# Four graph layers on one core: the reset-gated product in three f32r parts, a relation product per graph, and a new order list

### What is the reference?

```python
# layer 0: three gated steps, h starts as x
for _ in range(3):
    a  = adj @ h                                   # used as incoming and as outgoing sum
    av = concat([a, a])
    z  = sigmoid(lin(av, w3) + lin(h, u3))
    r  = sigmoid(lin(av, w4) + lin(h, u3))
    hv = tanh(lin(av, w5) + lin(r * h, u5))        # r * h: the reset-gated state
    h  = (1 - z) * h + z * hv
x = layernorm(x + h)
# layer 1: a relation per graph
q, k, v = x @ Wq.T, x @ Wk.T, x @ Wv.T
rel = adj.T * (q @ k.T)
rel = rel / norm(rel, axis=2)
x = layernorm(x + rel @ v)
# layer 2: attention with 8 heads, masked by adj; o = softmax(q k.T) @ v, then w_proj
o = attention(x) @ w_proj + b_proj
x = layernorm(x + o + layernorm(o) * ln_gamma + ln_beta)
# layer 3: graph attention, e from leaky_relu(s1 + s2) * adj, softmax
h = x @ W
x = layernorm(x + elu(softmax(e) @ h + beta * h))
```

### What does the change do?

`gate_v` takes the reset-gated state `rh` in a high and a low f32r part: ScalarE casts the high part and GpSimd subtracts for the low one, into the buffers `hh` and `hl`, which are free at that point. `relate` multiplies each graph with itself only, 64 by 64, in f32 instead of three f32r parts; GpSimd adds the two parts of `yT` for it, and VectorE no longer makes the low part of `tT`. `mix1` multiplies by graph on 64 partitions. `attend` alternates the two graphs of a pair from one product to the next. The order list is rewritten: scores 2 and the neighbours' product of step 2 move to the end of the turn, and other chunks change places. `parts3`, which `gate_v` now calls, stands in the code above.

```diff
 ORDER = [
-    ("B", "scores", 2, 1), ("A", "neighbours", 2, 1), ("B", "scores", 3, 1), ("A", "gate_u", 2, 1),
-    ("B", "softmax", 0, 1), ("A", "gate_r", 2, 1), ("A", "gate_z", 2, 1), ("C", "turn_att", 0, 1),
-    ("A", "gate_w", 2, 1), ("A", "gate_v", 2, 1), ("B", "softmax", 1, 1), ("C", "mix3", 0, 1),
-    ("B", "turn_probs", 0, 1), ("A", "update", 2, 1), ("A", "turn_h", 2, 1), ("C", "elu", 0, 1),
-    ("B", "attend", 0, 1), ("B", "divide", 0, 1), ("A", "turn_x", 0, 0), ("A", "neighbours", 0, 0), ("P", "prep_gates", 0, 0),
-    ("A", "stats_x", 0, 1), ("C", "stats", 2, 1), ("C", "turn_c", 0, 0), ("A", "gate_u", 0, 0),
-    ("A", "gate_r", 0, 0), ("A", "normalise_x", 0, 1), ("A", "gate_z", 0, 0), ("B", "turn_y", 0, 0),
-    ("C", "normalise", 2, 1), ("C", "project", 0, 0), ("C", "stats", 0, 0), ("A", "gate_w", 0, 0),
-    ("A", "gate_v", 0, 0), ("P", "prep_b", 0, 0), ("A", "update", 0, 0), ("B", "products_t", 0, 0), ("C", "residual2", 0, 0),
-    ("A", "turn_h", 0, 0), ("P", "prep_b_low", 0, 0), ("B", "products_v", 0, 0), ("B", "relate", 0, 0), ("C", "stats", 1, 0),
-    ("A", "neighbours", 1, 0), ("B", "mix1", 0, 0), ("C", "normalise", 1, 0), ("B", "residual1", 0, 0),
-    ("A", "gate_u", 1, 0), ("B", "stats_y", 0, 0), ("A", "gate_r", 1, 0), ("C", "turn_c", 1, 0),
-    ("B", "normalise_y", 0, 0), ("A", "gate_z", 1, 0), ("P", "prep_c", 0, 0), ("C", "products_s", 0, 0), ("B", "turn_y", 1, 0),
-    ("A", "gate_w", 1, 0), ("C", "products_s2", 0, 0), ("B", "product_q", 0, 0), ("B", "product_k", 0, 0),
-    ("B", "product_v", 0, 0), ("A", "gate_v", 1, 0), ("C", "logits3", 0, 0), ("B", "scores", 0, 0),
-    ("A", "update", 1, 0), ("C", "products_h", 0, 0), ("B", "scores", 1, 0), ("C", "softmax3", 0, 0),
-    ("A", "turn_h", 1, 0), ("P", "prep_done", 0, 0),
+    ("B", "scores", 3, 1), ("A", "gate_u", 2, 1), ("C", "turn_att", 0, 1), ("B", "softmax", 0, 1),
+    ("A", "gate_r", 2, 1), ("A", "gate_z", 2, 1), ("A", "gate_w", 2, 1), ("A", "gate_v", 2, 1),
+    ("C", "mix3", 0, 1), ("B", "softmax", 1, 1), ("A", "update", 2, 1), ("B", "turn_probs", 0, 1),
+    ("A", "turn_h", 2, 1), ("A", "stats_x", 0, 1), ("A", "turn_x", 0, 0), ("A", "neighbours", 0, 0),
+    ("P", "prep_gates", 0, 0), ("C", "elu", 0, 1), ("A", "normalise_x", 0, 1), ("B", "attend", 0, 1),
+    ("B", "divide", 0, 1), ("A", "gate_u", 0, 0), ("A", "gate_r", 0, 0), ("A", "gate_z", 0, 0),
+    ("C", "stats", 2, 1), ("C", "turn_c", 0, 0), ("A", "gate_w", 0, 0), ("B", "turn_y", 0, 0),
+    ("A", "gate_v", 0, 0), ("P", "prep_b", 0, 0), ("C", "normalise", 2, 1), ("A", "update", 0, 0),
+    ("C", "project", 0, 0), ("C", "stats", 0, 0), ("B", "products_t", 0, 0), ("B", "products_v", 0, 0),
+    ("A", "turn_h", 0, 0), ("P", "prep_b_low", 0, 0), ("C", "residual2", 0, 0), ("B", "relate", 0, 0),
+    ("A", "neighbours", 1, 0), ("B", "mix1", 0, 0), ("B", "residual1", 0, 0), ("B", "stats_y", 0, 0),
+    ("A", "gate_u", 1, 0), ("A", "gate_r", 1, 0), ("B", "normalise_y", 0, 0), ("A", "gate_z", 1, 0),
+    ("P", "prep_c", 0, 0), ("C", "stats", 1, 0), ("A", "gate_w", 1, 0), ("C", "normalise", 1, 0),
+    ("B", "turn_y", 1, 0), ("A", "gate_v", 1, 0), ("C", "turn_c", 1, 0), ("B", "product_q", 0, 0),
+    ("C", "products_s", 0, 0), ("B", "product_k", 0, 0), ("A", "update", 1, 0), ("C", "products_s2", 0, 0),
+    ("A", "turn_h", 1, 0), ("P", "prep_done", 0, 0), ("C", "logits3", 0, 0), ("B", "product_v", 0, 0),
+    ("A", "neighbours", 2, 0), ("C", "products_h", 0, 0), ("C", "softmax3", 0, 0), ("B", "scores", 0, 0),
+    ("B", "scores", 1, 0), ("B", "scores", 2, 0),
...
-        u5t = sb("u5t", [P, H, D])
+        u5h, u5l = sb("u5h", [P, H, D], F32R), sb("u5l", [P, H, D], F32R)
...
-        rh = tr
+        rh, rhh, rhl = tr, hh, hl
...
-        tTh, tTl = sb("tTh", [P, H, GT], F32R), sb("tTl", [P, H, GT], F32R)
+        yT, tT = sb("yT", [P, H, GT]), sb("tT", [P, H, GT])
...
-        relw, relsq = rel[:, 0, :, :], rel[:, 1, :, :]
+        relw, relsq = rel[:, 0, :, 0:N], rel[:, 1, :, 0:N]
...
+            def gate_r(g, step):
+                for f in range(H):
+                    pool.wait_ge(rhh_ready.s, rhh_ready.at(g, step * H + f + 1))
+                    nc.gpsimd.tensor_tensor(rhl[:, f, :], rh[:, f, :], rhh[:, f, :].bitcast(F32), ALU.subtract
+                                            ).then_inc(rhl_ready.s, 1)
+
...
+            def turn_y(g, n):
+                for f in range(H):
+                    pool.wait_ge(yTh_ready.s, yTh_ready.at(g, f + 1))
+                    pool.wait_ge(yTl_ready.s, yTl_ready.at(g, f + 1))
+                    if not first(g):
+                        pool.wait_ge(rel_ready.s, rel_ready.at(g - 1, 2))
+                    nc.gpsimd.tensor_tensor(yT[:, f, :], yTh[:, f, :].bitcast(F32), yTl[:, f, :].bitcast(F32), ALU.add
+                                            ).then_inc(yT_whole.s, 1)
+
             def mix1(g, n):
-                pool.wait_ge(norm2_copied.s, norm2_copied.at(g, 1))
+                pool.wait_ge(norm2_copied.s, norm2_copied.at(g, 2))
...
             def gate_v(g, step):
                 k = H * step
-                gate_weights(g, step, 6, 4)
-                for f in range(H):
-                    cols = slice(f * P, (f + 1) * P)
-                    dst = psA[:, f, :]
-                    for c in range(H):
-                        if f == 0:
-                            pe.wait_ge(rh_ready.s, rh_ready.at(g, k + c + 1))
-                        last = nc.tensor.matmul(dst, u5t[:, c, cols], rh[:, c, :], start=False, stop=(c == H - 1))
-                    last.then_inc(v_ready.s, 1)
+                gate_weights(g, step, 6, 5)
+                for f in range(H):
+                    parts3(psA[:, f, :], u5h, u5l, rhh, rhl, slice(f * P, (f + 1) * P), False, True,
+                           arrival=(rhh_ready, rhl_ready, g, k) if f == 0 else None).then_inc(v_ready.s, 1)
 
...
             def relate(g, n):
 
-                pe.wait_ge(tTh_ready.s, tTh_ready.at(g, H))
-                pe.wait_ge(tTl_ready.s, tTl_ready.at(g, H))
-                for t in range(T):
-                    cols = slice(t * P, (t + 1) * P)
-                    n = 0
+                pe.wait_ge(tT_copied.s, tT_copied.at(g, H))
+                pe.wait_ge(yT_whole.s, yT_whole.at(g, H))
+                for t in range(T):
                     for c in range(H):
-                        for y_, t_ in ((yTh, tTh), (yTh, tTl), (yTl, tTh)):
-                            last = nc.tensor.matmul(tok(pair1)[:, t, 0:P], y_[:, c, cols], t_[:, c, cols],
-                                                    start=n == 0, stop=n == 3 * H - 1)
-                            n += 1
+                        for b in range(2):
+                            cols = slice(t * P + b * N, t * P + (b + 1) * N)
+                            last = nc.tensor.matmul(tok(pair1)[b * N:(b + 1) * N, t, 0:N], yT[:, c, cols], tT[:, c, cols],
+                                                    start=c == 0, stop=c == H - 1)
                     if t % 2 == 1:
                         last.then_inc(rel_ready.s, 1)
 
             def mix1(g, n):
-                for k in range(2):
-                    pe.wait_ge(v1_copied.s, v1_copied.at(g, 2))
-                    pe.wait_ge(relw_ready.s, relw_ready.at(g, k + 1))
-                    for t in (2 * k, 2 * k + 1):
-                        last = nc.tensor.matmul(tok(pair0)[:, t, :], relw[:, t, :], v1[:, t, :], start=True, stop=True)
-                    last.then_inc(mix1_ready.s, 1)
-                for t in range(T):
-                    pe.wait_ge(relsq_ready.s, relsq_ready.at(g, t // 2 + 1))
-                    last = nc.tensor.matmul(pair1[:, 0, t:t + 1], relsq[:, t, :], ones_col[:, :], start=True, stop=True)
-                last.then_inc(norm2_ready.s, 1)
+
+                pe.wait_ge(v1_copied.s, v1_copied.at(g, 2))
+                pe.wait_ge(relw_ready.s, relw_ready.at(g, 2))
+                pe.sem_inc(passed_pe.s, 1)
+                for half in range(2):
+                    for j in range(2):
+                        for b in (half, 1 - half):
+                            t = 2 * ((b + half) % 2) + j
+                            rows = slice(b * N, (b + 1) * N)
+                            last = nc.tensor.matmul(tok(pair0)[rows, t, :], relw[rows, t, :], v1[rows, t, :],
+                                                    start=True, stop=True)
+                            if half == 1 and j == 1:
+                                last.then_inc(mix1_ready.s, 1)
+                pe.wait_ge(relsq_ready.s, relsq_ready.at(g, 2))
+                pe.sem_inc(passed_pe.s, 1)
+                for t in range(T):
+                    for b in range(2):
+                        rows = slice(b * N, (b + 1) * N)
+                        last = nc.tensor.matmul(pair1[rows, b, t:t + 1], relsq[rows, t, :], ones_col[rows, :],
+                                                start=True, stop=True)
+                        if t == T - 1:
```

(47 more changed lines are left out.)

### Where does the old version spend its time?

One profiled execution on the slowest core, in us unless ns is written; L12 is line 12 of the kernel. 1 busy time (PEld: TensorE's weight loads), 2 busy tenths in 40 slices (PEclk: granted clock), 3 DMA queues, 4 the chain that ended last, 5 costly groups with the idle time before them and its releaser, 6 DMA issues.

```text
span 1648.9 us, 28744 instructions
## 1 busy us (share of the span) xinstructions
PE 1532.7 (93%) x11149; PEld 1249.8 (76%) x11149; DVE 1081.0 (66%) x2438; ACT 871.8 (53%) x1568; POOL 278.3 (17%) x293
## 2 busy tenths in 40 slices
PE   7899999999999999999999999999999999999753
PEld 6687777878777787877878787787878778787652
DVE  4454758678585766858576685857668585776643
ACT  4444555555555555555555555555555555555432
POOL 4000111202021120202112021211202121120311
PEclk9899999999999999999999999999999999999785
DMA  4000000000000000000000000000000000000000
GB/s 139 1 14 1 14 2 1 26 1 26 0 25 0 0 25 0 25 0 25 0 0 25 0 25 0 25 0 0 25 0 25 0 25 0 0 13 1 14 14 13
DMA packets 20888, 22.00 MB, mean 13 GB/s; under 512 B 1552, under 2 KB 19728, under 8 KB 20848
## 3 DMA queue, kind: packets, MB, share of 16 engines
q1 hardware_dynamic: 20224, 21.04, 3.9%
q0 software_dynamic: 624, 0.40, 0.1%
HBM read 13.05 MB, written 8.39 MB: 13 GB/s over the span
## 4 chain that ended last, share of the span: by engine, by line
PE 72%; DVE 17%; ACT 7%; issue 3%; POOL 1%; DMA 0%; DVEq 0%; ACTq 0%; SPq 0%; POOLq 0%
PE psA L481 32%; PE psB L481 6%; PE psB L496 5%; PE psA L568 5%; PE psA L521 4%; PE psC L496 3%; DVE th L1047 3%; DVE h L1050 3%; DVE th L1044 3%; PE psB L629 3%; ACT vbd L910 2%; PE psB L587 2%; PE psC L742 2%; PE psB L640 2%; PE psC L481 2%
## 5 line engine op out<-in xcount | busy, mean ns | idle before, releaser
L1044 DVE TENSOR_TENSOR th<-th,h 128x512 f32<-128x512 f32 x96 | 66.0, 688 | 207.7 <-ACT th L836 207.7
L568 PE MATMUL psA<-tr,u5t 128*128 128x512 f32 x384 | 172.5, 592 | 0.0
L407 POOL TENSOR_TENSOR pre<-pre,y 128x512 f32<-128x512 f32 x32 | 41.8, 1324 | 683.5 <-DVE pre L1203 683.5
L836 ACT ACTIVATE th<-psA,bias_h 128x512 f32<-128x512 f32 x96 | 66.0, 688 | 148.2 <-PE psA L568 147.9
L568 PEld LDWEIGHTS psA<-tr,u5t 128*128 128x128 f32 x384 | 71.6, 189 | 71.7 <-issue 69.0
L816 ACT COPY tz<-psA 128x512 f32<-128x512 f32 x96 | 56.1, 584 | 95.0 <-PE psA L481 95.0
L1032 DVE SCALAR_TENSOR_TENSOR tr<-tr,h 128x512 f32<-128x512 f32 x96 | 65.1, 689 | 51.4 <-ACT tr L824 50.9
L521 PE MATMUL psA<-adjT_bd,h_tok 128*128 128x128 f32 x512 | 73.5, 304 | 26.4 <-ACT h_tok L849 26.4
L806 ACT CAST hh<-h 128x512 fp32r<-128x512 f32 x96 | 58.1, 624 | 75.2 <-DVE h L1050 75.2
L824 ACT ACTIVATE tr<-psA,bias_r 128x512 f32<-128x512 f32 x96 | 65.9, 687 | 52.0 <-PE psA L481 51.9
L481 PE MATMUL psA<-hh,u3h 128*128 128x512 f32 x192 | 81.4, 424 | 12.9 <-DVE al L1027 12.0
(11 more groups left out here) (239 smaller groups left out, 4578.3 us busy)
## 6 DMA issues: line engine op xcount, KB each, us to landing
x_in<-in_x_dram SPq DMA_DIRECT2D x16, 512.0 KB, 4.1
out_dram<-y SPq DMA_DIRECT2D x16, 512.0 KB, 3.0
probs<-in_L_gnn_w_w_dram SPq DMA_DIRECT2D x2, 512.0 KB, 6.4
y<-in_L_gnn_w_qkv_dram SPq DMA_DIRECT2D x2, 384.0 KB, 9.4
probsT<-in_L_gnn_u_w_dram SPq DMA_DIRECT2D x2, 256.0 KB, 6.4
probsT<-in_L_gnn_w_w_dram SPq DMA_DIRECT2D x1, 512.0 KB, 7.8
pre<-in_L_gnn_Wv_dram SPq DMA_DIRECT2D x1, 256.0 KB, 8.6
pre<-in_L_gnn_Wq_dram SPq DMA_DIRECT2D x1, 256.0 KB, 9.6
```

What stands on the lines that cost most here:

```text
L568: last = nc.tensor.matmul(dst, u5t[:, c, cols], rh[:, c, :], start=False, stop=(c == H - 1))
L836: nc.scalar.activation(th[:, f, :], psA[:, f, :], ACT.Tanh, bias=bias_h[:, f:f + 1]).then_inc(th_ready.s, 1)
L1044: TT(th[:, f, :], th[:, f, :], h[:, f, :], ALU.subtract).then_inc(d_ready.s, 1)
```

### How fast was the old version?

| | |
|---|---|
| time, median of 3 | 1647.67 us (1646.66 to 1651.08) |
| profiled execution | 1650.75 us, span 1648.9 us |
| TensorE matmul busy | 1532.7 us (93%), 11149 instructions |
| TensorE weight load busy | 1249.8 us (76%) |
| VectorE busy | 1081.0 us (66%) |
| ScalarE busy | 871.8 us (53%) |
| GpSimd busy | 278.3 us (17%) |
| chain that ended last | TensorE 72%, VectorE 17%, ScalarE 7%, issue 3%, GpSimd 1% |
| mean granted TensorE clock | 0.971 of full speed |

### What happened to the run time?

Faster: a run takes 5.7% less time than it did.

The changed kernel took 1553.72 us (median of 4 runs, 1552.6 to 1555.62) against 1647.16 us; the ratio is 0.9429 (95% interval 0.9411 to 0.9448), 93 us less.

What follows compares the result with a forecast made beforehand. The prediction took TensorE, busy for 93% of the span, to bound the kernel. Shorter products gave -63 us and the order of waits -6 us: 1647.7 - 69 = about 1578 us, range 1550 to 1610.

Steps and rivals of the forecast that it cites:

- what leaves TensorE's list leaves the time: On TensorE, busy 93% and rarely pausing mid-run: work removed from its list shortens the time, unless the new order opens waits.
- The order term: In the rewritten list: h_tok wait (26.4 us) and some 10 us of gate waits go, new waits add 30; net -6 us.
- gate waits: Waits at the gate products that the new order would make vanish, some 10 us.
- two new ones: x's transposes behind h's, and the first step's neighbours' product behind the shortened relation: 1 to 2 us per group, about +30.
- The product terms: On TensorE: gated product -32 us, relation -21, values product -10, first mix no gain but its norms a little; together -63.
- The way to slower: Gated state's split, ScalarE to GpSimd, delays 48 products by 1.8 us each: 86 us, about 1664 us; chance of slower 0.04.

### Why the forecast of 1578 us was in range, and where its reasons were wrong

The forecast was 1578 us (1550 to 1610), from 63 us of products made shorter and 6 us net from the order list. Measured were 1553.7 us, 93 us less than before. The time fell in the range partly by luck, since the two terms missed in opposite directions.

**The main cause is the two together, and the order list is the larger half.** With the new list alone the kernel took 1603.6 us, 44 us less. With the new products alone, in the old list, it took 1635.5 us, only 12.5 us less. Together they give 93: the products are worth 50 us once the new list stands, and the list 82 once the products are short.

**The step that failed: "what leaves TensorE's list leaves the time".** The forecast read it from a busy share of 93% and put a condition on it, that the new order opens no waits. The old order already had the waits. The chain that ended last ran through TensorE for only 72% of the span; about half of the other 28% were hand-overs of the gated state, TensorE to ScalarE to VectorE and back (VectorE's three instructions of its update alone 8%), with too little other work on TensorE behind them. With the new products in the old list, TensorE met these sooner: the wait for the state h grew from 12.8 to 25.3 us and that for the low part of the neighbours' sum from 12.0 to 20.9 us. The faster values product shows it plainly: it saved 0.62 us a turn there, and the wait behind it rose from 0.86 to 1.51. The split of the gated state also put two ScalarE casts, 1.23 us together, ahead of the normalisation of y, whose transposes then took 2.0 instead of 0.79 us; no run took these casts alone out. By the starts in the traces, the changed products and the one right behind the gated product became 4.4 us a turn shorter; a turn of the loop became 1.0 us shorter (96.22 to 95.19).

**The order term was mis-sized: 6 us forecast, 44 measured alone.** The forecast took one wait away (26.4 us for the transposed state h_tok; 1.8 us stayed) and some 10 us of gate waits (the 12.0 us for the low part of the neighbours' sum fell to 0.7), and set two new ones against them. The first came as said, 1.23 us a turn where the transposes of x follow those of h, 18.5 us in all. The second, at the neighbours' product behind the shortened relation, came to 1.8 us in total; in its stead the first mix stands for 0.96 us a turn, 13.5 us. The profile names no releaser for it; in the timeline VectorE ends its masking of the relation at 742.34 us and the mix starts at 742.44; ahead of the masking VectorE worked on the residual of the attention, which the new list places before it, and the new mix waits for both halves of the mask where the old one began after the first. With the new products in the old list the mix stood for only 0.4 us in all; which of the changed places makes the wait was not tried.

What was left out is larger. A turn of the loop at full clock became 2.0 us shorter with the new list and the old products (96.22 to 94.22). And in the old list TensorE ran slower: its granted clock in mid-run (160 to 1380 us) fell in four places with the old products and in seven with the new ones, and the time lost there, the missing share of the clock added up over stretches of 4 us, was 6.8 and 13.7 us (the latter in an execution of 1642.0 us); with the new list it was 0.0 for either set of products. With the old list and the new products TensorE was busy for 1.77 us of one stretch of 4.00 us, at full clock, and in the next, without a pause, the mean granted clock was 0.59 of 2.4 GHz, so most of it at 1.2 GHz. The Trainium skill, page "TensorE: Matmul & The Clock Gate", section "What's actually happening", says that the clock is gated by how busy the engine has been; the trace agrees, with those numbers beside it. The new list does not keep the clock up by itself: with the old relation put back in it, the clock fell in two places of the same range (3.4 us lost). Over the whole span the lost time was 48.2 us before and 29.1 us with the new list and the old products, as the ends of the run also lost less. So of the 48 us between these two traces the clock is about 19 by this estimate, and some 15 turns, 2.0 us each, are about 30.

**Which part of the list.** With the new products, the old list and only its tail replaced, so that the product that makes the attention's v (`product_v`) fills the time in which h_tok is copied, and the query and key products the time of the state's update, the kernel took 1581.2 us: 54 of the 82 us. The waits for h_tok and h fell by 34 us together. In the head of the turn, which was left alone, the two large waits stayed as they were (21.0 and 10.3 us) and a new one opened, 6.7 us for ScalarE's tanh of the reset gate. So these are mostly waits at single places, which work put behind them closes, and not one chain that reopens elsewhere in full. Of the 63 us between the two traces TensorE's idle time is 30; the other 33 are busy time of the same instructions, and the time lost to the clock fell by 25 (63.9 to 39.0). What in the head gives the remaining 27 us was not split further.

**The product terms were sized well, for the new list.** Taken back one at a time there, the f32r gate cost 24.9 us (forecast 32), the relation with its mix and norms 25.4 (forecast 21 and a little), the alternating values product 9.6 (forecast 10): 59.9 against 63. All at once they are worth only 50, but not because they overlap: in mid-run the turn became 1.39, 1.46 and 0.58 us longer with one of them taken back, and 3.43 us longer with all three (90.79 to 94.22), which is the same sum; in the 3.43 us the new wait of the mix, 0.96 us, is already taken off. The difference lies outside these turns and matches the clock: over the whole span it cost 29.1 us with all the old products in the new list, 39.7 us in the changed kernel, and 41.4, 46.8 and 38.1 us with one part taken back. In the relation's 25.4 us there is also a wait, 10.3 us in all, of the old relation for the low part that VectorE makes.

**The way to slower did not come.** GpSimd's subtraction took 1.30 us a piece, and the gated product stood idle before it for 0.0 us: about 5.5 us of other gate products lie between the reset gate and the product.

The time landed 24 us below the forecast because the products, in the new list, gave 13 us less than was forecast and the list 38 us more.

### What carries over to other kernels?

A busy share of 93% does not make an engine the bound: TensorE's lay between 91 and 94% in all eight kernels, from 1553.7 to 1647.2 us. The share of the chain that ended last, 72% before, pointed to the waits, but it did not rank the kernels either: with the new products and only the tail of the list replaced it was 65% at 1581.2 us. Shortening work between two hand-overs paid little here (12.5 us) until other work stood behind them (50 us): reorder first or along with it, and test the two apart, since 12.5 and 44 us became 93 together. A new small cast on a helper engine can be paid for by whatever stands behind it on that engine's list. And a wait can cost more than its own time where the engine's clock falls behind it.

### What did the runs show of the hardware?

- An f32 product of 512 columns takes TensorE twice about 0.43 us (8 in 3.43 us), its three f32r parts 3 x 0.23 = 0.69 us: three parts in f32r cost less than one in f32.
- Two products on different 64-column halves overlap better when they alternate one by one than four by four: 64 instructions in 2.03 instead of 2.65 us. The Trainium skill, page "TensorEngine Tiling (Array Packing)", section "Key Properties", says that tiles work independently of each other; the trace agrees, with the order of issue as a condition.
- In tiles of 128 by 64, 32 instructions of 64 columns took 1.08 us, and in tiles of 64 by 64, 16 of one column took 0.54 us: 0.034 us each in both. In the latter tiles 16 of 256 columns took 1.75 us, 0.11 us each: at 1 and 64 columns the number of instructions set the time here, at 256 the columns did.
